# Engine orders and PSUM homes of a two-layer cross-attention and FFN kernel laid out anew, with 7 zero products in place of 19

### What does this kernel compute?

```python
# x: (8, 512, 256), ctx: (8, 64, 256); H = 16 heads of 16
x = x + L0_xattn(layernorm(x), ctx, wq, wk, wv, wo, rel_bias)   # softmax(q k + bias) v wo, bias by distance bucket
x = x + L0_ffn(layernorm(x), router_w, router_b, expert_w, expert_b)
        # top-1 of 8 experts: gate * (x @ expert_w[idx] + expert_b[idx])
x = x + L1_xattn(layernorm(x), ctx, Wq, bq, Wk, bk, Wv, bv, Wo, bo)
x = x + L1_ffn(layernorm(x), fast_b, w_fc, w_proj, u, v, gate)
        # h = bitlinear(x, w_fc) + gate * (x v^T fast_b^T u^T);  bitlinear(relu(h)^2, w_proj)
        # bitlinear rounds the weights to -1, 0, 1 times a scale per row
```

### What was edited?

The orders of GpSimd, ScalarE, VectorE and TensorE are given anew, and nearly every piece has another PSUM bank. SyncE's order, which issues the transfers, is unchanged. The number of zero products goes from 19 to 7: five stay ahead of `ka0/0`, those at `m01/0`, `s0/0`, `s1/0`, `q1/1` and `l/0` go, `f1/0` has one instead of four, and `m10/0` gets one. No instruction of the real work is added or removed. The diff, without the rest of the bank table and without the orders of GpSimd and ScalarE:

```diff
@@ -91,11 +91,11 @@
...
-    bl 0 | ka0 1 | va0 7 | x0 2 3 | q0 4 6 | m00 1 1 | m01 7 2 | m02 2 7 | m03 0 1 | t0 7 3 | s0 3540 2064 | w0 5 7
...
+    bl 0 | ka0 1 | x0 2 3 | q0 5 6 | sa 4 | m01 2 7 | m03 1 2 | m00 0 6 | m02 7 4 | s0 3450 6103 | t0 7 2 | g0 1
...
-FILL = {("ka0", 0): 5, ("m01", 0): 1, ("s0", 0): 5, ("f1", 0): 4, ("s1", 0): 1, ("q1", 1): 1, ("l", 0): 2}
+FILL = {("ka0", 0): 5, ("f1", 0): 1, ("m10", 0): 1}
...
@@ -112,31 +112,31 @@
...
     "dve": """
-        n0t/0 n0s/0 n0a/0 bl/0 n0t/1 n0b/0 n0s/1 n0a/1 n0c/0 n0b/1 n0c/1 ka0/0 sa/0 q0/0 k0/0 m03/0 m01/0 m00/0 m02/0
-        q0/1 a0/0 m00/1 m01/1 g0/0 a1/0 m02/1 f0/0 m03/1 we0/0 d0/0 va0/0 sf/0 we1/0 we2/0 r0/0 we3/0 ob0/0 oa0/0
-        n1a/0 d0/1 n1b/0 n1c/0 g1/0 r0/1 ka1/0 x1/0 ob0/1 va1/0 g/0 oa0/1 oh/0 n1a/1 n1b/1 n1c/1 st/0 x1/1 xm/0 xn/0
-        gs/0 g/1 oh/1 b/0 ea0/0 xm/1 eb0/0 xn/1 eb1/0 gs/1 ea1/0 eb2/0 ea2/0 n2t/0 n2s/0 b/1 eb0/1 n2a/0 ea0/1 n2b/0
-        n2c/0 ea2/1 n2s/1 eb2/1 n2t/1 n2a/1 n2b/1 m13/0 m12/0 m11/0 m10/0 n2c/1 f1/0 m13/1 m10/1 d1/0 m11/1 m12/1
-        r1/0 ob1/0 oa1/0 n3a/0 sr/0 n3b/0 n3c/0 d1/1 x3/0 r1/1 ob1/1 oa1/1 n3a/1 l/0 n3b/1 n3c/1 c0/0 x3/1 c1/0 c3/0
-        l/1 c2/0 c0/1 c2/1 c1/1 c3/1 ya/0 yb/0 ya/1 yb/1
+        n0s/0 n0t/0 n0a/0 n0b/0 n0c/0 bl/0 n0t/1 n0s/1 n0a/1 n0b/1 n0c/1 ka0/0 sa/0 q0/0 k0/0 m00/0 m02/0 q0/1 m03/0
+        m01/0 a0/0 g0/0 m00/1 f0/0 m03/1 m02/1 m01/1 we0/0 d0/0 va0/0 we1/0 a1/0 we2/0 sf/0 r0/0 we3/0 ob0/0 oa0/0
+        d0/1 n1a/0 n1b/0 n1c/0 r0/1 ka1/0 x1/0 ob0/1 oa0/1 n1a/1 g/0 va1/0 oh/0 n1b/1 n1c/1 st/0 xm/0 x1/1 xn/0 g1/0
+        g/1 oh/1 gs/0 b/0 ea0/0 xm/1 xn/1 eb0/0 ea1/0 eb1/0 eb2/0 gs/1 ea2/0 n2s/0 n2t/0 n2a/0 b/1 n2b/0 n2c/0 ea0/1
+        ea2/1 n2s/1 eb0/1 eb2/1 n2t/1 n2a/1 m11/0 m12/0 n2b/1 m13/0 m10/0 n2c/1 f1/0 m12/1 m11/1 d1/0 m10/1 m13/1
+        r1/0 oa1/0 ob1/0 n3a/0 n3b/0 n3c/0 d1/1 sr/0 x3/0 r1/1 l/0 ob1/1 oa1/1 n3a/1 n3b/1 n3c/1 c0/0 x3/1 c1/0 c3/0
+        l/1 c2/0 c0/1 c1/1 c3/1 c2/1 ya/0 yb/0 ya/1 yb/1
     """,
     "pe": """
-        bl/0 ka0/0 x0/0 x0/1 q0/0 sa/0 q0/1 m01/0 m03/0 m00/0 m02/0 s0/0 t0/0 m00/1 m01/1 g0/0 z0/0 m02/1 m03/1 s0/1
-        f0/0 w0/0 t0/1 va0/0 d0/0 sb/1 z0/1 r0/0 v0/0 g1/0 w0/1 ob0/0 oa0/0 d0/1 v0/1 ka1/0 r0/1 x1/0 va1/0 ob0/1
-        oa0/1 g/0 eb0/0 ea0/0 h/0 mk/0 eb1/0 x1/1 ea1/0 b/0 g/1 eb2/0 ea2/0 mk/1 eb3/0 ea3/0 h/1 eb0/1 ea0/1 ea1/1
-        b/1 eb1/1 ea2/1 eb2/1 ea3/1 x2/0 eb3/1 q1/0 f1/0 m13/0 m10/0 m12/0 m11/0 s1/0 t1/0 x2/1 z1/0 q1/1 w1/0 m13/1
-        m12/1 m11/1 m10/1 d1/0 v1/0 r1/0 t1/1 s1/1 z1/1 ob1/0 oa1/0 sr/0 w1/1 x3/0 d1/1 v1/1 r1/1 l/0 ob1/1 oa1/1
-        c0/0 c1/0 i0/0 c2/0 x3/1 i1/0 i2/0 c3/0 i3/0 c1/1 l/1 pb0/0 pb1/0 c0/1 i0/1 i1/1 c2/1 i2/1 pb2/0 pa0/0 c3/1
-        i3/1 pa1/0 pa2/0 pa0/1 pb0/1 pa3/0 pb3/0 pa1/1 pa2/1 pa3/1 pb1/1 pb2/1 pb3/1
+        bl/0 ka0/0 x0/0 x0/1 sa/0 q0/0 q0/1 m02/0 m00/0 m03/0 m01/0 s0/0 t0/0 m00/1 g0/0 z0/0 m03/1 m01/1 f0/0 m02/1
+        s0/1 w0/0 t0/1 va0/0 d0/0 sb/1 z0/1 g1/0 r0/0 v0/0 w0/1 ob0/0 oa0/0 d0/1 v0/1 va1/0 r0/1 ka1/0 x1/0 ob0/1
+        oa0/1 g/0 eb1/0 eb0/0 ea0/0 mk/0 h/0 x1/1 ea1/0 b/0 g/1 eb2/0 ea2/0 mk/1 ea3/0 h/1 eb3/0 ea2/1 b/1 ea0/1
+        ea1/1 ea3/1 eb0/1 eb2/1 eb3/1 x2/0 eb1/1 q1/0 f1/0 m11/0 m12/0 m10/0 m13/0 s1/0 t1/0 x2/1 z1/0 q1/1 w1/0
+        m12/1 m11/1 m13/1 m10/1 d1/0 v1/0 r1/0 t1/1 s1/1 z1/1 oa1/0 ob1/0 sr/0 w1/1 x3/0 d1/1 v1/1 r1/1 l/0 ob1/1
+        oa1/1 c0/0 i0/0 c1/0 c2/0 i1/0 x3/1 c3/0 i3/0 pb0/0 i2/0 l/1 c0/1 c1/1 pb1/0 i0/1 i1/1 c3/1 i3/1 pb2/0 c2/1
+        pb0/1 i2/1 pa0/1 pa0/0 pa1/0 pa2/0 pb3/0 pa3/0 pa1/1 pb1/1 pa2/1 pa3/1 pb2/1 pb3/1
     """,
 }
 ORDERS = {e: [(w.split("/")[0], int(w.split("/")[1])) for w in text.split()] for e, text in PROGRAMS.items()}
```

More of the change, by code:

```diff
@@ L93 @@
 for _text in """
-    bl 0 | ka0 1 | va0 7 | x0 2 3 | q0 4 6 | m00 1 1 | m01 7 2 | m02 2 7 | m03 0 1 | t0 7 3 | s0 3540 2064 | w0 5 7
[L95 to L98, removed]
+    bl 0 | ka0 1 | x0 2 3 | q0 5 6 | sa 4 | m01 2 7 | m03 1 2 | m00 0 6 | m02 7 4 | s0 3450 6103 | t0 7 2 | g0 1
+    f0 1 | w0 5 4 | va0 4 | d0 7 3 | r0 2 2 | v0 7 0 | g1 5 | ob0 6 1 | oa0 1 3 | ka1 4 | x1 6 0 | va1 7 | g 0 3
+    eb0 4 4 | ea0 6 1 | h 3 1 | mk 1 3 | eb1 2 | ea1 7 | b 1 6 | eb2 0 7 | ea2 5 3 | x2 2 3 | q1 0 2 | f1 5
+    m13 3 7 | m10 2 0 | m12 1 1 | m11 6 3 | s1 4706 1340 | t1 1 5 | w1 5 2 | d1 4 0 | v1 6 7 | r1 2 4 | ob1 6 6
+    oa1 7 2 | sr 5 | x3 1 7 | l 3 6 | c0 0 2 | c1 5 0 | c2 1 7 | c3 4 5 | pb0 3 4 | pa0 6 1
 """.replace("\n", "|").split("|"):
@@ L114 @@
     "pool": """
-        n0a/0 n0a/1 k00/0 k10/0 n1a/0 k01/0 n1a/1 n2b/0 k11/0 n2a/0 n2a/1 ub/0 ua/0 n2b/1 n3a/0 n3a/1 ya/0 yb/0
+        n0a/0 n0a/1 k00/0 k10/0 n1a/0 k01/0 k11/0 n1a/1 n2b/0 n2a/0 n2a/1 ub/0 n2b/1 ua/0 n3a/0 n3a/1 ya/0 yb/0
     """,
     "act": """
-        bl/0 x0/0 x0/1 k0/0 q0/0 es/0 q0/1 et/0 t0/0 z03/0 z02/0 z01/0 z00/0 we0/0 w0/0 t0/1 we1/0 d0/0 we2/0 z00/1
-        z01/1 z02/1 z03/1 v0/0 we3/0 w0/1 d0/1 v0/1 x1/0 sp/0 h/0 mk/0 g/0 x1/1 tw0/0 tw/0 tf0/0 tf1/0 mk/1 tw1/0
@@ L120 @@
-        tf2/0 tf/0 g/1 h/1 tf3/0 tg/0 x2/0 q1/0 p1/0 tx/0 t1/0 x2/1 z10/0 z12/0 z11/0 z13/0 q1/1 p1/1 w1/0 d1/0 v1/0
-        t1/1 z11/1 z10/1 z13/1 z12/1 w1/1 d1/1 x3/0 v1/1 l/0 c0/0 x3/1 c1/0 c3/0 l/1 c2/0 c0/1 c2/1 c1/1 c3/1
+        bl/0 x0/0 x0/1 k0/0 q0/0 es/0 q0/1 et/0 t0/0 z01/0 z03/0 z00/0 z02/0 we0/0 we1/0 w0/0 t0/1 we2/0 d0/0 we3/0
+        z00/1 z01/1 z03/1 z02/1 v0/0 w0/1 d0/1 v0/1 x1/0 sp/0 mk/0 x1/1 h/0 tw0/0 tf0/0 g/0 tf1/0 tf2/0 mk/1 tf3/0
+        h/1 tf/0 g/1 tw/0 tw1/0 tg/0 tx/0 x2/0 q1/0 p1/0 t1/0 x2/1 z11/0 z12/0 z10/0 z13/0 q1/1 p1/1 w1/0 d1/0 v1/0
@@ L122 @@
+        t1/1 z10/1 z13/1 z12/1 z11/1 w1/1 x3/0 d1/1 v1/1 l/0 c0/0 x3/1 c1/0 c3/0 l/1 c2/0 c0/1 c1/1 c3/1 c2/1
     """,
     "dve": """
-        n0t/0 n0s/0 n0a/0 bl/0 n0t/1 n0b/0 n0s/1 n0a/1 n0c/0 n0b/1 n0c/1 ka0/0 sa/0 q0/0 k0/0 m03/0 m01/0 m00/0 m02/0
-        q0/1 a0/0 m00/1 m01/1 g0/0 a1/0 m02/1 f0/0 m03/1 we0/0 d0/0 va0/0 sf/0 we1/0 we2/0 r0/0 we3/0 ob0/0 oa0/0
-        n1a/0 d0/1 n1b/0 n1c/0 g1/0 r0/1 ka1/0 x1/0 ob0/1 va1/0 g/0 oa0/1 oh/0 n1a/1 n1b/1 n1c/1 st/0 x1/1 xm/0 xn/0
-        gs/0 g/1 oh/1 b/0 ea0/0 xm/1 eb0/0 xn/1 eb1/0 gs/1 ea1/0 eb2/0 ea2/0 n2t/0 n2s/0 b/1 eb0/1 n2a/0 ea0/1 n2b/0
```

### What does the profiler show before the change?

How to read it: one execution, slowest core, us unless ns; L and a number is a source line. 1 busy time by engine, 2 the same in 40 slices (tenths; PEclk the granted TensorE clock), 3 DMA queues, 4 the chain that set the end, 5 groups by cost and what they waited for, 6 DMA issues and landing times.

```text
span 117.9 us, 2196 instructions; the slowest of 8 cores (115.9 to 117.9 us)
## 1 busy us (share of the span) xinstructions
PE 101.1 (86%) x741; PEld 64.5 (55%) x741; DVE 83.1 (70%) x219; ACT 62.3 (53%) x124; POOL 22.8 (19%) x51
## 2 busy tenths in 40 slices
PE   0396999886988899999999999799895898999980
PEld 0354774453545585554444456464573487878850
DVE  0244436768999798688989986954746457999881
ACT  4000559276993372598991025496571513999700
POOL 8722520000000220200003702029602002000050
PEclk9999999999999999999999999999999999999999
DMA  3899997999950000007044000131300000000004
GB/s 56 209 203 288 327 206 83 264 303 356 340 227 0 0 6 0 0 3 95 0 89 92 0 0 0 34 63 23 66 0 0 6 0 0 0 0 6 0 28 152
DMA packets 9551, 10.39 MB, mean 88 GB/s; under 512 B 6492, under 2 KB 7972, under 8 KB 9028
## 3 DMA queue, kind: packets, MB, share of 16 engines
q1 hardware_dynamic: 9444, 10.22, 33.7%
q10 hardware_dynamic: 96, 0.03, 0.1%
HBM read 8.39 MB, written 0.55 MB: 76 GB/s over the span
## 4 chain that ended last, share of the span: by engine, by line
PE 50%; DVE 29%; DMA 6%; issue 5%; ACT 4%; SPq 2%; POOL 1%; DVEq 0%; POOLq 0%
PE ps L1081 15%; PE ps L1343 6%; PE ps L1351 6%; PE ps L1344 6%; DMA x<-x 6%; DVE rl L1040 5%; DVE ew_s L1036 4%; DVE mx L884 4%; PE ps L1138 3%; DVE x L909 2%; DVE st L912 2%; DVE sfc L1000 2%; PE ps L1201 2%; ACT rdx L653 2%; PE ps L1315 2%
## 5 line engine op out<-in xcount | busy, mean ns | idle before, releaser
L487 POOL TENSOR_TENSOR rstd<-ve,neghalf 128x2 f32<-128x2 f32 x8 | 5.6, 698 | 51.9 <-DVE ve L854 51.9
L884 DVE TENSOR_REDUCE mx<-ps 128x8 bf16<-128x512 f32 x16 | 10.2, 679 | 4.4 <-PE ps L1081 4.4
L604 ACT ACTIVATE prob<-ps 128x512 f32<-128x512 f32 x16 | 8.3, 606 | 2.8 <-PE ps L1221 2.8
L566 ACT ACTIVATE xT<-ps 128x512 f32<-128x512 f32 x4 | 2.4, 598 | 13.5 <-PE ps L1138 13.4
L1343 PE MATMUL ps<-ewh,rh 128*128 128x512 f16 x24 | 9.1, 379 | 0.0
L1344 PE MATMUL ps<-ewl,rh 128*128 128x512 f16 x24 | 9.1, 379 | 0.0
L861 DVE TENSOR_SCALAR xn<-x,mv,rstd 128x256 f32<-128x256 f32 x16 | 6.0, 409 | 3.8 <-POOL rstd L487 3.8
L843 DVE BATCH_NORM_STATS2 st<-x 128x6 f32<-128x256 f32 x8 | 3.2, 422 | 7.9 <-DMA x<-x 7.6
L704 ACT ACTIVATE prob<-ps,cs 128x256 f32<-128x256 f32 x16 | 6.6, 467 | 4.0 <-PE ps L1406 4.0
L1138 PE MATMUL ps<-con_s,xn 128*128 128x128 f32 x32 | 6.1, 320 | 2.7 <-DVE xn L861 1.6
L1081 PE MATMUL ps<-wvo_s,att 128*128 128x256 f32 x32 | 7.8, 388 | 0.6 <-DVE att L898 0.6
(11 more groups left out here) (191 smaller groups left out, 245.2 us busy)
## 6 DMA issues: line engine op xcount, KB each, us to landing
ew_s<-ew SPq DMA_DIRECT2D x2, 1024.0 KB, 8.8
wvo_s<-wvo SPq DMA_DIRECT2D x2, 512.0 KB, 9.7
wfc_s<-wfc SPq DMA_DIRECT2D x1, 1024.0 KB, 11.8
wp_s<-wp SPq DMA_DIRECT2D x1, 1024.0 KB, 14.1
bst<-bias_lines SPq DMA_DIRECT2D x2, 320.0 KB, 6.6
x<-x SPq DMA_DIRECT2D x4, 128.0 KB, 4.2
wkq_s<-wkq SPq DMA_DIRECT2D x1, 512.0 KB, 12.4
out<-x SPq DMA_DIRECT2D x4, 128.0 KB, 1.8
```

Source lines behind the costliest of these rows:

```text
L604: act.activation(prob[l][:].rearrange("p (m r) t -> p m r t", m=KT)[:, :, r, cols(c)], psum(f"s{l}", c, r)[:].rearrange("p (m t) -> p m t" ...
L884: dve.tensor_reduce(dst, src, X, ALU.max).then_inc(emptied(f"m{l}{k}", c)[0], 1)
```

### How fast was the old version?

| | |
|---|---|
| time, median of 3 runs | 119.31 us (119.19 to 119.52) |
| the profiled execution | 119.7 us, span 117.9 us on its slowest core |
| spans of the 8 cores | 115.9 to 117.9 us |
| granted TensorE clock of the cores | 0.997 to 1.000 |
| PE busy | 101.1 us (86%), 741 matmuls |
| DVE busy | 83.1 us (70%), 219 instructions |
| ACT busy | 62.3 us (53%), 124 instructions |
| POOL busy | 22.8 us (19%), 51 instructions |
| share of the chain that ended last | PE 50%, DVE 29%, DMA 6%, issue 5%, ACT 4% |

### What happened to the run time?

The kernel now needs 1.1% less time.

| | before | after |
|---|---|---|
| time, median of all five executions | 119.31 us (119.19 to 119.69) | 118.13 us |
| time, median of those compared | 119.31 us (all five) | 117.93 us (three: 117.90, 117.93, 118.13) |
| the profiled execution | 119.7 us | 118.13 us |
| its span on the slowest core | 117.9 us | 116.3 us |
| spans of the 8 cores | 115.9 to 117.9 us | 112.8 to 116.3 us |

The ratio of after to before is 0.9889, 95% interval 0.9857 to 0.9922: 1.1% faster, about 1.3 us.

What follows compares the result with a forecast made beforehand. The prediction took no single engine to bound the kernel, the last chain being mostly TensorE and VectorE by turns. Its terms, 0.65 + 0.27 = 0.92 us, led to 118.5 us, range 117.2 to 119.8 us.

Steps and rivals of the forecast that it cites:

- Three of the four zero products at `f1/0`: At `f1/0` on the chain, four zero products take 0.86 us together; dropping three was to win 0.65 us.
- `l/0`, a small step of the last FFN, moved into an earlier wait of VectorE: Last FFN stage: `l/0` ahead of `ob1/1` on VectorE was to remove 0.27 us of idle time before `c0/0`.
- Most other zero products: Those at `s0/0` and `l/0` run where TensorE would wait anyway, so dropping them was to give nothing back.
- The rest of the new order: All other order changes in the kernel were taken as neutral, with wide room both ways.
- The strongest way to the other side: Products wait for banks VectorE or ScalarE has not emptied, at two or three places by 0.4 to 0.7 us: 119.7 us.

### Why the time fell, and where the prediction was right and wrong

The time fell by 1.18 us, from 119.31 to 118.13 us (117.93 us as the median of the three executions compared), within the predicted range of 117.2 to 119.8 us and near the forecast 118.5 us. That is luck in good part: the forecast added two terms, 0.65 and 0.27 us, of which only the second was real, and two effects of larger size, of opposite sign, were not in it. (119.31 less 0.92 is 118.4; the forecast stood at 118.5 without a reason for the rest.)

**The main cause.** The new orders and banks take 2.0 us from everything behind the first maxima of the softmax, on every core: 0.49 us up to the first expert product (25.53 to 25.04 us), 1.39 us from there to the last product (69.78 to 68.39 us) and 0.19 us behind it. Put into the kernel before alone, the new orders of the last FFN stage (its banks kept) won 0.66 us of the 1.39 and 0.16 of the 0.19, and the whole time then stood at a ratio of 0.9894 to the kernel before, against 0.9889 for the whole change. About 0.4 us more arise among the experts: 0.57 us at the end of their products, of which 0.44 us are left when the second attention adds its first residual. The two kernels run the same products there, and in the trace most of it is that the transposes of `x1/1` and `x2/0` began 0.36 and 0.35 us after the start of the product ahead of them and now begin 0.11 and 0.22 us after it, and that their own products follow one another faster. The last 0.35 us or so are an idle time of 0.39 us of VectorE ahead of its last low part that is gone; why is open. These two shares, and the 0.49 us ahead of the experts, are read from the traces; no run isolated their edits.

**What was given back.** The first maxima came 0.5 us later on the slowest core and 1.5 us later on the median core (19.4 us against 17.9). TensorE starts at the lower of its two clock levels, 1.2 GHz: the sixteen fp32 products of q took 6.58 us on the slowest core, where all but the last few ran ahead of the rise, and 3.72 us on the one core that had risen before them. It rose to 2.4 GHz at a median of 17.3 us, against 13.4 us before. The new order puts four small products of 16 columns (`sa/0`) ahead of these sixteen instead of between their halves. With this piece alone put back, the rise came at a median of 14.4 us and the first maxima at 17.7 us; why the place of these small products matters no run shows. In that run the first expert product came no sooner (44.35 against 44.40 us), because on seven of eight cores the clock then fell to 0.50 again, after TensorE had waited for VectorE's maxima. With one zero product ahead of the first maxima product and five ahead of the scores as well, as the kernel before has them, no core of the profiled execution fell back, and the first expert product came at 42.4 us instead of 44.4 us. So the zero products that the change dropped had a use, and in its profiled execution the late rise hid their loss. The hiding is not complete, nor are the zero products a guarantee: a mean clock below 0.99, the mark of such a fall, stands on 6 of 24 cores over the changed kernel's three executions, on 22 of 32 with `sa/0` alone put back, on 2 of 32 with the zero products back too, and on 9 of 120 in the kernel before. The Trainium skill says, on the page "TensorE: Matmul & The Clock Gate", in Part 1, The HAM clock gate, that "the default state is throttled, and activity releases the throttle"; the traces agree, 634 ns for a product ahead of the rise and 379 ns behind it. The same page of the Trainium skill, in Seeing it yourself, warns that recorded clock events have been seen to be unreliable on trn2; here the rows show 1.00 over a start that the durations show to be at half rate, as the record has no entry ahead of the rise.

**Point by point.**

- *Three of the four zero products at `f1/0`, ahead of the second layer's first maxima products, give 0.65 us.* Wrong, and this is the step that failed. With only the table of zero products changed, the stretch from the first expert product to the last product, which holds them, took 69.77 us against 69.78. The step read their 0.86 us off the chain of waits, where they stand because TensorE was busy with them; behind them the next product would have waited for ScalarE's q, which ended at 73.00 us, when the zero products ended at 72.99. In the changed kernel and in the one with only the table changed that wait shows, 0.49 us.
- *`l/0`, a small step of the last FFN, moved into an earlier wait of VectorE gives 0.27 us.* Right. With this move alone the stretch took 69.44 us, 0.34 us less.
- *Most other zero products give nothing back.* Right for time won, but it left out that those at the start help to keep TensorE's clock up: with the new table alone four of eight cores fell to 0.50 at about 22 us, and those cores lost 1.1 us up to the first expert product. The whole time of that kernel stayed the same all the same (ratio 1.0006).
- *The rest of the new order is neutral.* Wrong in both directions: without `l/0` it won about 1.7 us behind the first maxima and lost 0.5 to 1.5 us ahead of them.
- *The strongest way to the other side: new waits for PSUM banks.* No stretch behind the first maxima became longer, so no such loss shows; single bank waits were not priced. The loss that did come was in TensorE's clock, for which the prediction had no term.

The sum of 0.92 us came near 1.18 us by luck: the 1.7 us that it missed were nearly cancelled by the 0.65 us that were not there and by the 0.5 to 1.5 us lost at the start.

### What carries over to other kernels?

A filler on the chain of waits is worth what the instruction behind it could have started earlier, not its own length: look up when that instruction's other inputs landed. Before dropping fillers or moving small products to the start of a matmul sequence, compare the durations of like products over the first 20 us of each core; a step from 634 to 379 ns tells more than a clock row of 1.00. Where cores of one kernel differ, cut the span at a few milestones first: here all stretches behind the first maxima agreed to 0.1 us on nearly all cores, so small gains could be read that the whole time hides.

### What did the runs show that was not expected?

- A longer slow start can be nearly free: with `sa/0` alone put back the rise came 2.9 us earlier (medians 14.4 and 17.3 us) and the first expert product only 0.05 us, because a fall of the clock followed.
- A core can fall with TensorE partly busy: the clock fell on core 4 of that run after TensorE had been idle for no longer than 1.28 us at a time; it was busy for 1.15 of the 2 us up to 18 us, and the clock stayed at 0.50 from about 18.6 to 28.8 us. With the early zero products in place too a core can fall: with `l/0` moved in the kernel before, one core stood at 0.50 from 34.9 to 38.3 us.
- The moment of the rise differs from core to core by 6 us and more in one execution (9.9 to 16.1 us before), and with it the core's whole span.
- VectorE's last low part stood 0.39 us idle with both operands ready, on a kernel with the old banks and either order of the last stage, and not with the new banks and orders. Why is open.
